# Last layer's dt rows through DRAM, running sums turned by TensorE, two taps moved to VectorE, and a later start for GpSimd

**Profile.** One profiled execution on the slowest core, in us unless ns is written; L12 is line 12 of the kernel. 1 busy time (PEld: TensorE's weight loads), 2 busy tenths in 40 slices (PEclk: granted clock), 3 DMA queues, 4 the chain that ended last, 5 costly groups with the idle time before them and its releaser, 6 DMA issues.

```text
span 4261.3 us, 30394 instructions
## 1 busy us (share of the span) xinstructions
PE 3613.3 (85%) x8338; PEld 1490.2 (35%) x8338; DVE 3385.4 (79%) x2275; ACT 2967.3 (70%) x2105; POOL 2728.4 (64%) x1319
## 2 busy tenths in 40 slices
PE   5888888889688888888968888888896888888888
PEld 2333333335233333234523333323452333333344
DVE  6999997278699998727879999872787999987287
ACT  6999974065699997406479999740747999973074
POOL 4999987041499997604149999760415999975041
PEclk8999999989799999998979999999897999998889
DMA  2222321000122231100012223200001222320000
GB/s 66 85 99 94 119 69 31 0 8 1 60 94 89 99 119 68 28 0 8 1 60 97 93 92 124 75 16 0 8 4 66 94 94 94 114 89 1 0 8 8
DMA packets 67283, 242.54 MB, mean 57 GB/s; under 512 B 9125, under 2 KB 9945, under 8 KB 65849
## 3 DMA queue, kind: packets, MB, share of 16 engines
q1 hardware_dynamic: 67096, 240.41, 17.0%
HBM read 230.42 MB, written 9.96 MB: 56 GB/s over the span
## 4 chain that ended last, share of the span: by engine, by line
PE 43%; DVE 37%; issue 13%; ACT 4%; DVEq 1%; PEldq 0%; ACTq 0%; POOL 0%; POOLq 0%; SPq 0%; DMA 0%; PEld 0%
PE PS L1192 42%; DVE ARENA L937 24%; DVE ARENA L915 3%; DVE PS L862 2%; DVE ARENA L1149 1%; ACT ARENA L732 1%; DVE ARENA L830 1%; DVE ARENA L922 1%; PE PS L1413 1%; ACT ARENA L644 0%; PEldq L324 0%; ACT ARENA L633 0%; DVE ARENA L1135 0%; ACTq L324 0%; DVEq L933 0%
## 5 line engine op out<-in xcount | busy, mean ns | idle before, releaser
L1192 PE MATMUL PS<-ARENA,IDENT 128*128 128x512 f32 x3872 | 1873.9, 624 | 371.6 <-DVE ARENA L937 201.2
L464 POOL TENSOR_TENSOR ARENA<-ARENA 128x1024 f32<-128x1024 f32 x768 | 1789.5, 2368 | 122.0 <-DVE ARENA L922 89.3
L937 DVE TENSOR_TENSOR_SCAN ARENA<-PS,ARENA 128x1024 f32<-128x1024 f32 x768 | 1706.1, 2270 | 102.4 <-ACT PS L623 93.0
L1192 PE MATMUL PS<-ARENA 96*96 96x512 f32 (+7 forms) x3168 | 1289.3, 566 | 102.3 <-DVE ARENA L830 41.9
L1192 PEld LDWEIGHTS PS<-ARENA,IDENT 128*128 128x128 f32 x3872 | 706.3, 194 | 1536.7 <-DVE ARENA L937 629.4
L1192 PEld LDWEIGHTS PS<-ARENA 128*128 128x128 f32 (+4 forms) x3168 | 562.2, 183 | 812.3 <-issue 671.0
L644 ACT ACTIVATE ARENA<-ARENA,GCOL,A 128x2048 f32<-128x2048 f32 x384 | 783.4, 2087 | 2.4
L426 POOL TENSOR_TENSOR ARENA<-ARENA 128x1024 f32<-128x1024 f32 (+1 forms) x168 | 408.6, 2432 | 389.6 <-ACT ARENA L556 375.9
L633 ACT ACTIVATE ARENA<-ARENA 128x1024 f32<-128x1024 f32 x192 | 385.4, 2007 | 0.0
L780 ACT ACTIVATE ARENA<-ARENA,A 128x4608 f32<-128x4608 f32 x48 | 197.8, 4137 | 141.2 <-PE PS L1192 141.0
L505 ACT ACTIVATE GV<-GV,EPS 96x2 f32<-96x2 f32 x17 | 5.0, 295 | 354.9 <-DVE GV L823 354.9
(11 more groups left out here) (153 smaller groups left out, 2649.6 us busy)
## 6 DMA issues: line engine op xcount, KB each, us to landing
ARENA<-bc_rows SPq DMA_DIRECT2D x288, 512.0 KB, 3.7
STREAM<-bc_rows SPq DMA_DIRECT2D x96, 512.0 KB, 3.5
z_rows<-ARENA SPq DMA_DIRECT2D x12, 512.0 KB, 2.6
ARENA<-z_rows SPq DMA_DIRECT2D x12, 512.0 KB, 7.5
ARENA<-in_w SPq DMA_DIRECT2D x8, 576.0 KB, 5.5
ARENA<-in_ke SPq DMA_DIRECT2D x4, 1008.0 KB, 9.8
ARENA<-in_x SPq DMA_DIRECT2D x5, 768.0 KB, 5.2
STREAM<-in_x SPq DMA_DIRECT2D x4, 768.0 KB, 12.8
```

The source lines that it names most:

```text
L464: nc.gpsimd.tensor_tensor(slot, slot, by, ALU.mult).then_inc(drive_ready, 1)
L937: v.tensor_tensor_scan(w, a, w, 0.0, ALU.mult, ALU.add).then_inc(h_ready, 1)
L1192: return nc.tensor.matmul(to, w, x, start=start, stop=stop)
```

**Old kernel.**

| | us |
|---|---|
| median of 3 runs | 4266.89 |
| profiled execution, its own time | 4263.15 |
| its span | 4261.3 |
| TensorE matmul busy | 3613.3 (85%) |
| VectorE busy | 3385.4 (79%) |
| ScalarE busy | 2967.3 (70%) |
| GpSimd busy | 2728.4 (64%) |
| mean granted TensorE clock, share of full speed | 0.934 |
| chain that ended last: TensorE / VectorE / issue / ScalarE | 43% / 37% / 13% / 4% |
| DMA, issue to landing: broadcast row from DRAM to ARENA, 512 KB | 3.7 |
| DMA, issue to landing: `z_rows` store, 512 KB | 2.6 |

**Computes.**

```python
x = x + L0(gn(x))   # selective scan in four directions, 384 channels, 16 states
x = x + L1(gn(x))   # 7x7 depthwise, layer norm, 192 -> 768 -> 192 with GELU
x = x + L2(gn(x))   # hexagonal 3x3 convolution, 7 taps
x = x + L3(gn(x))   # below

def L3(x):
    z, xBC, dt = split(x @ in_proj_w.T)              # 384, 384 + 64 + 64, 3 heads
    xBC = depthwise3x3(xBC) + conv_b
    xBC = xBC * sigmoid(xBC)                         # Silu
    dts = softplus(dt + dt_bias)                     # one row of 1024 per head
    # four orders of the pixels; per head, with cs = cumsum(dts):
    # y[l] = sum over s <= l of (C[l].B[s]) * exp(A * (cs[l] - cs[s])) * dts[s] * x[s]
    y = sum_of_four_orders(y + Ds * x)
    y = y * silu(z)
    y = y * rsqrt(mean(y * y) + 1e-5) * norm_w
    return y @ out_proj_w.T
```

**Change tried.**

- The three rows of dt go another way: TensorE transposes `DTS` (128 x 24), VectorE copies the result, a DMA stores it to DRAM, and three DMAs broadcast a row each to 128 partitions. The scan takes its first operand from one zero in PSUM, read again for each element. The spreading products and the sums over partitions go away.
- `CUMS` is taken from eight TensorE transposes of each head's `CUM`, of which VectorE copies and negates every 128th column; the masked product and the reduction go away.
- ScalarE and GpSimd handle seven taps of B in place of nine (six adds in place of eight); VectorE adds the last two.
- ScalarE runs the second and third gate Silus (`unmix`) each ahead of a group of four state Silus.
- GpSimd waits for `xn_ready[2]`, the norm in the hexagonal layer, before it builds `DIAG3` and clears `PAD3`.

```diff
 # SyncE
                 for n in range(2, STAGES):
+                    if n == 5:
+                        sp.wait_ge(dtc_ready, b + 1)
+                        settle(sp)
+                        sp.dma_start(dt_rows.rearrange("j (s q) -> (j s) q", s=SB), DTC).then_inc(dtc_stored, 16)
+                        sp.wait_ge(dtc_stored, b * 16 + 16)
+                        settle(sp)
+                        for j in range(HD):
+                            sp.dma_start(DTROW[:, j, :], dt_rows[j:j + 1, :].to_broadcast([128, T])).then_inc(dt_row[j], 16)
                     stage_end(sp, b, n)
 # GpSimd
                 stage_end(pool, b, 3)
+                pool.wait_ge(xn_ready[2], b + 1)
+                settle(pool)
                 diagonals(DIAG3, lambda d, t: CONV3[:, 4, t:t + 1], 1, TAPS3_PE, 128).then_inc(diags_ready[2], 1)
                 nc.gpsimd.memset(PAD3[:, :, :, :], 0.0).then_inc(pads_clear, 1)
                 stage_end(pool, b, 4)
-                add_products(XC[:, 2, :], PROD3, 4, PRODUCTS - 16, 8, pool_conv_done[2])
-                add_products(B3, PROD3, 5, PRODUCTS - 8, 8, pool_conv_done[3])
+                add_products(XC[:, 2, :], PROD3, 4, PRODUCTS - 14, 8, pool_conv_done[2])
+                add_products(B3, PROD3, 5, PRODUCTS - 6, 6, pool_conv_done[3])
 # ScalarE
                     if i == 0:
-                        act.wait_ge(pool_conv_done[3], b + 1)
+                        act.wait_ge(b3_ready, b + 1)
...
                 input_silu(2)
-                tap(3, (7,))
                 input_silu(1)
-                tap(3, (8,))
+                unmix(1)
                 state_silu(1)
-                unmix(1)
+                unmix(2)
                 state_silu(0)
-                unmix(2)
 # VectorE
+                floor = PS[:, 1, HALF - 1:HALF]
+
                 def cumulate(j):
 
-                    dve.wait_ge(row_ready, b * HD + (j + 1))
-                    v.tensor_tensor_scan(CUM[:, j, :], banks(0), SPREAD[:, j, :], 0.0, ALU.add, ALU.max).then_inc(cum_ready, 1)
-                    dve.wait_ge(cum_ready, b * HD + (j + 1))
-
-                    diag = SPREAD[:, j, :].rearrange(by_block, s=SB)
-                    st.done(v.scalar_tensor_tensor(diag, CUM[:, j, :].rearrange(by_block, s=SB), -1.0, eye, ALU.mult, ALU.mult))
-                    st.done(v.tensor_reduce(CUMS[:, j * SB:(j + 1) * SB], diag, AX_X, ALU.add))
+                    dve.wait_ge(dt_row[j], b * 16 + 16)
+                    v.tensor_tensor_scan(CUM[:, j, :], DTROW[:, j, :], floor.to_broadcast([128, T]), 0.0,
+                                         ALU.add, ALU.max).then_inc(cum_ready, 1)
+
+                def keep_columns(j):
+
+                    dve.wait_ge(cum_turned, b * HD + (j + 1))
+                    for h in range(2):
+                        at = j * SB + 4 * h
+                        ins = v.tensor_scalar(CUMS[:, at:at + 4],
+                                              PS[:, (0, 2, 3)[(2 * j + h) % 3], :].rearrange("p (s q) -> p s q", s=4)[:, :, 0],
+                                              -1.0, None, ALU.mult)
+                    ins.then_inc(cums_kept, 1)
...
-                st.done(softplus(SPB, DTS, softplus_exps3, softplus_logs3))
-                for j in range(HD):
-                    v.tensor_tensor(SPREAD[:, j, :].rearrange(by_block, s=SB), eye,
-                                    DTS[:, j * SB:(j + 1) * SB].unsqueeze(2).to_broadcast([128, SB, 128]),
-                                    ALU.mult).then_inc(spread_ready, 1)
+                softplus(SPB, DTS, softplus_exps3, softplus_logs3).then_inc(dts_ready, 1)
+                dve.wait_ge(dts_turned, b + 1)
+                v.tensor_copy(DTC, PS[0:HD * SB, 1, 0:128]).then_inc(dtc_ready, 1)
                 input_conv(1)
                 cumulate(0)
...
                 cumulate(1)
+                dve.wait_ge(pool_conv_done[3], b + 1)
+                for t in (7, 8):
+                    view = PAD3[:, 3, t // 3:t // 3 + SIDE, t % 3:t % 3 + SIDE]
+                    ins = v.scalar_tensor_tensor(grid(B3), view, CONV3[:, 3, t:t + 1], grid(B3), ALU.mult, ALU.add)
+                    if t == 7:
+                        st.done(ins)
+                ins.then_inc(b3_ready, 1)
+                keep_columns(0)
                 cumulate(2)
+                keep_columns(1)
+                keep_columns(2)
 # TensorE
-                def spread_row(j):
-
-                    pe.wait_ge(spread_ready, b * HD + (j + 1))
-                    if j >= 1:
-                        pe.wait_ge(cum_ready, b * HD + j)
-                    sums(0, 128, lambda i: SPREAD[:, j, :], 1).then_inc(row_ready, 1)
+                def turn_sums(j):
+
+                    pe.wait_ge(cum_ready, b * HD + (j + 1))
+                    if j == 0:
+                        pe.wait_ge(c3_ready, b + 1)
+                    else:
+                        pe.wait_ge(cums_kept, b * HD + j)
+                    for i in range(SB):
+                        to = PS[:, (0, 2, 3)[(2 * j + i // 4) % 3], 128 * (i % 4):128 * (i % 4) + 128]
+                        ins = nc.tensor.transpose(to, CUM[:, j, 128 * i:128 * i + 128], IDENT[:, :])
+                    ins.then_inc(cum_turned, 1)
...
                 input_block(3)
+                pe.wait_ge(dts_ready, b + 1)
+                nc.tensor.transpose(PS[0:HD * SB, 1, 0:128], DTS, IDENT[:, :]).then_inc(dts_turned, 1)
                 input_block(4)
-                spread_row(0)
                 gate_block(0)
                 pe.wait_ge(diags_ready[2], b + 1)
                 pe.wait_ge(pad3_filled, b * 5 + 5)
                 diagonal_conv(BANK3[4], 128, DIAG3[:, 0], PAD3[:, 4], TAPS3_PE, 3).then_inc(pe_conv_done[2], 1)
-                spread_row(1)
                 gate_block(1)
-                spread_row(2)
+                turn_sums(0)
                 gate_block(2)
+                turn_sums(1)
+                turn_sums(2)
```

More of the change, by code:

```diff
@@ L41 @@
 FIRST = len(TAPS0_POOL) - 1
-PRODUCTS = FIRST + 2 * (len(TAPS_POOL) - 1) + 8 + 8
+PRODUCTS = FIRST + 2 * (len(TAPS_POOL) - 1) + 8 + 6
 class Steps:
@@ L58, in end @@
         assert self.n == self.per, (self.sem, self.n)
-ACT_STEPS, DVE_STEPS, STAGES = 6, 90, 6
+ACT_STEPS, DVE_STEPS, STAGES = 6, 84, 6
 def build(nc, x, win, conv0, small0, alog0, wx, wdt, wout, dw1, small1, w0, b0, w1, ke,
-          win3, conv3, small3, wz3, wout3, wdt3, ident, group, tri, out, bc_rows, z_rows):
+          win3, conv3, small3, wz3, wout3, wdt3, ident, group, tri, out, bc_rows, z_rows, dt_rows):
     with ExitStack() as ctx:
@@ L175, in build @@
         PROD3 = area(13696, 2 * T).rearrange("p (s t) -> p s t", s=2)
-        SPREAD = area(7168, 3 * T).rearrange("p (j t) -> p j t", j=HD)
+        DTROW = area(7168, 3 * T).rearrange("p (j t) -> p j t", j=HD)
+        DTC = area(35576, 128, HD * SB)
         SPB = [area(22200 + 32 * i, HD * SB) for i in range(6)]
@@ L289, in build @@
         pe_conv_done = [sem(f"pe_conv_done{i}") for i in range(3)]
-        spread_ready = sem("spread_ready")
-        row_ready = sem("row_ready")
+        dts_ready = sem("dts_ready")
+        dts_turned = sem("dts_turned")
+        dtc_ready = sem("dtc_ready")
+        dtc_stored = sem("dtc_stored")
+        dt_row = [sem(f"dt_row{i}") for i in range(HD)]
+        floor_ready = sem("floor_ready")
         cum_ready = sem("cum_ready")
+        cum_turned = sem("cum_turned")
+        cums_kept = sem("cums_kept")
         dtv_ready = sem("dtv_ready")
@@ L295, in build @@
         c3_ready = sem("c3_ready")
+        b3_ready = sem("b3_ready")
         g_ready = sem("g_ready")
@@ L706, in tap @@
                 def tap(block, taps):
-                    to, base = (XC[:, 2, :], PRODUCTS - 16) if block == 2 else (B3, PRODUCTS - 8)
+                    to, base = (XC[:, 2, :], PRODUCTS - 14) if block == 2 else (B3, PRODUCTS - 6)
                     act.wait_ge(pad3_filled, b * 5 + ORDER3.index(block) + 1)
@@ L1050, in _ @@
                 group_norm(3, [grid(XN[:, c, :]) for c in range(CB)])
-                by_block = "p (s q) -> p s q"
-                eye = IDENT[:, :].unsqueeze(1).to_broadcast([128, SB, 128])
                 def input_conv(i):
@@ L1059, in input_conv @@
                     dve.wait_ge(conv3_done, b * 2 + (i + 1))
+                floor = PS[:, 1, HALF - 1:HALF]
                 def cumulate(j):
-                    dve.wait_ge(row_ready, b * HD + (j + 1))
-                    v.tensor_tensor_scan(CUM[:, j, :], banks(0), SPREAD[:, j, :], 0.0, ALU.add, ALU.max).then_inc(cum_ready, 1)
-                    dve.wait_ge(cum_ready, b * HD + (j + 1))
-                    diag = SPREAD[:, j, :].rearrange(by_block, s=SB)
-                    st.done(v.scalar_tensor_tensor(diag, CUM[:, j, :].rearrange(by_block, s=SB), -1.0, eye, ALU.mult, ALU.mult))
-                    st.done(v.tensor_reduce(CUMS[:, j * SB:(j + 1) * SB], diag, AX_X, ALU.add))
+                    dve.wait_ge(dt_row[j], b * 16 + 16)
```

(4 more changed lines are left out.)

**Estimate beforehand.** Four images run one after another in barriered stages, so savings count four times: 4.7 + 5.7 = 10.4 us per image, about 42 us, from 4266.9 to about 4225 us, with 4210 to 4241 holding it 8 times in 10.

**After the run.** Change in run time: -0.96%.

The changed kernel takes 4224.07 us (median of 4 runs, 4220.38 to 4225.84), the kernel before 4266.11 us in the same runs. The ratio is 0.9904, 95% interval 0.9891 to 0.9916: 42 us, 1.0% faster.

What follows compares the result with a forecast made beforehand.

Steps and rivals of the forecast that it cites:

- the second term: Last layer's input stage: without spreading products, masked products and reductions, the end set by ScalarE comes about 5.7 us earlier per image.
- The norm write in the hexagonal stage: Hexagon norm: GpSimd waits until VectorE's 6.30 us write is done, then runs under matmuls; frees about 4.7 us per image.
- a colder TensorE: TensorE: a colder clock may take some of the gain back; no size given.
- The second convolution was to wait only for its fill: Last layer's input stage, VectorE: second convolution waits only for its fill at 887.5, and C is merged near 908.5.
- The end now hangs on B: Last layer's input stage: GpSimd's six adds end near 914, two VectorE taps add 2.7 us, giving 916.9.
- ScalarE's queue: Last layer's input stage: ScalarE, relieved of two taps, does the last gate near 918.5; B's Silus end near 925.1.
- may also run a little faster: Last layer's input stage: GpSimd's adds, counted at 2.53 us each, may speed up with the spreading gone; no size given.
- The strongest way to the other side: DRAM rows land 30 us or more late, delaying C's merge, and GpSimd disturbs VectorE: about 4280 us; slower, chance 0.03.

**Why the prediction was right.**

The forecast of 4225 us (4210 to 4241) met 4224.07 us, faster by 1.0% as forecast. It had two terms, for the hexagonal stage and for the input stage of the last layer (the fourth and the fifth of six). Both mechanisms were there: GpSimd no longer holds up VectorE's norm write in the hexagonal stage (61.9 to 57.4 us), and ScalarE's chain to the end of the input stage is shorter because VectorE and GpSimd feed it earlier and it has two taps less (73.9 to 67.5 us). That the number came within 1 us is in part luck, as the second term was too small and a loss without a size stood against it.

**The norm write in the hexagonal stage.** Forecast: 6.30 us shrink to about 1.5, worth 4.7 us per image, with GpSimd's postponed work under the matmuls. The write fell to 1.53 us and the stage by 4.4 us on average; with the wait alone taken out the kernel took 4239.4 us and the write 6.30 us again. So 15 of the 42 us, or 16.9 by the stage times of the traces (61.65 without the wait, 57.43 with it), are this one wait. The matmuls behind it took 0.8 us longer (50.60 to 51.39): the granted clock was 0.50 through their first 6.0 us, where before it was 0.72 in the second 3.0 of them. The forecast had named this as what a colder TensorE may take back, without a size. By the Trainium skill, SBUF — State Buffer, Who interferes with whom, a VectorE operation in a two-port mode and a GpSimd operation take the shared port pair as an exclusive lock, and the second one "fully blocks". The traces agree on the blocking (an instruction of 0.80 us lasts 5.58 until a clear of 4.92 us is over, the clear is not slowed). On its end they differ: the page has the pair held for the whole instruction, and here, with the clear cut into five of 1.0 us, VectorE stayed out for all five (5.73 us).

**The fifth stage.** Forecast, on the clock of the kernel before: VectorE's relief merges C near 908.5, B's taps are in at 916.9, ScalarE is through the last gate Silu near 918.5 and through B's Silus near 925.1, 5.7 us earlier. Measured, ScalarE ended 7.8 us earlier in the first image, and 6.4 us per image were left by the time the sixth stage had its first scaled inputs. Its parts (measured times have the 4.2 us added by which the stage began earlier in the changed kernel):

- The second convolution was to wait only for its fill: it did, C was merged at 908.7, and the dt rows landed some 5 us before they were wanted, though a broadcast took 5.1 us to land and not the 3.7 that the broadcasts of other rows took before.
- "The end now hangs on B", that is on GpSimd's adds and the two taps moved to VectorE, is the step that missed. B's taps were in at 914.4 (916.9 forecast), and B's Silus began only at 916.5, when ScalarE had run through its queue. The forecast's own sum says as much, since its 918.5 for ScalarE is later than its 916.9 for the taps; the sentence and the sum disagree.
- The mis-sized term is ScalarE's queue: through the last gate Silu at 916.5 and through B's Silus at 922.9, where 918.5 and 925.1 were forecast, about 2 us per image. ScalarE's products wait for GpSimd's adds, and its seventh product of B began 1.8 us sooner than in the kernel before. GpSimd's last six adds began 1.8 us sooner too, since VectorE's spreading products had stretched the four adds next to them (11.86 us before, 9.68 after; with the old dt path put back they took 11.85 again). They took 2.43 us each in place of 2.53, with the first masked product gone from among them (with it put back the six took 15.42 us in place of 14.58). The forecast had this as "may also run a little faster", at nothing.
- A colder TensorE was named without a size. After 5.33 us without work it does the first eight transposes of the sixth stage in 1.94 us at a granted clock of 0.50, where they took 1.06 us before, and the rest of that stage takes 0.8 to 0.9 us longer in three of the four images. The too small gain and this loss nearly cancel by chance, which is why 10.4 us per image were forecast and 10.35 measured by the stage times (4.4 and 6.4, less 0.5 in the sixth stage).

**What made the gain in the fifth stage.** It is the work taken from VectorE, worth half of it alone, and then the taps taken from ScalarE, which are worth the other half behind a relieved VectorE. The dt route and the turned sums alone, with nine taps and the old Silu order, brought the stage from 73.9 to 70.65 us (4236.8 us in all, wait on the norm included). The two moved taps brought it to 67.4. Without the route the moved taps and the new order of the Silus (the gate Silus ahead of the state Silus) made it 79.3 us and the kernel 4274.4 us, slower than before. 4.7 us of that stage are a wait of ScalarE for TensorE's last gate block, which the new order brings; the moved taps with the old route and the old order were not tried, and by the rows at least 2 us of loss would be left (an estimate: B's taps are in 67.5 us after the stage start, where B's Silus had begun at 65.4). The new Silu order is worth nothing: with the old one put back the kernel took 4222.1 us, and the sixth stage was 0.9 us per image shorter. TensorE then does its last gate block late, has only 0.50 us without work at the barrier and goes on at a granted clock of 1.00. Where ScalarE kept all nine taps the new order even cost 13.9 us (4250.7 against 4236.8 us). With the turned sums replaced by the old masked product and reduction the stage took 71.3 us, so of some 7.4 us of VectorE work per image (2.45 us per head) about 3.8 counted; part of that is the first product, which lasts 3.19 us among GpSimd's adds where the later two take 1.2. The turned sums on TensorE go away in the same kernel, and its sixth stage is 1.0 us longer, so the split is not clean.

The strongest way to the other side, late DRAM rows, had a wide margin: the rows came about 5 us before the scan wanted them, some 7 us after their store was issued, where that way was told with 30 or more. What splits the 3.2 us of the route between the rows through DRAM and the sums of TensorE was not tried with the old taps.

**What to carry to other kernels.**

When a short VectorE operation shows several times its usual length, look at what GpSimd does at that moment: if its work can wait behind the operation and under someone else's, a single wait on a semaphore is worth nearly the whole difference (here 4.2 us of stage for 4.8 us of write). Cutting the GpSimd work into five pieces back to back did not let VectorE in. And a move of work between engines is best judged after the queue that ends the stage is known: the same two taps were worth 3.2 us per image behind a relieved VectorE, while in front of a late one, and with the new Silu order, they went with a stage longer by 5.4 us.

**What the runs showed of the hardware.**

- A TENSOR_SCALAR from SBUF to SBUF can be held far past its length by GpSimd, even one of 24 columns. In the changed kernel this one at 880.16 lasts 1.17 us and ends at 881.33; GpSimd's add, begun at 878.95, ends at 881.29. The next two operations of the same size take 0.17 and 0.18 us. In the kernel before, the same one lasts 1.17 us and ends at 885.15, the add at 885.11.
- Back-to-back GpSimd clears (5 in 5.07 us) kept VectorE out for the whole run of them; no gap between them let the write in.
- A last gate block of eight matmuls took 3.70 us at a granted clock of 1.00 after 1.21 us of idle time in the changed kernel, 6.73 us at 0.54 after 3.98 us of idle time with nine taps of B on ScalarE, 6.13 us at 0.59 after 8.57 us with nine taps and the old Silu order, and 5.85 us at 0.62 after 5.73 us with the old order alone. So the idle time just before it does not give the length by itself.
- A scan whose second operand is one zero in PSUM, read again for each of 1024 elements, took 2.29 us, as long as with a full operand in SBUF in the kernel before (2.29).
